# Decoder layer on one core: the second half of a segment's attention issued inside the next segment, and the division of the probabilities on VectorE

## The chip, the cores and the metric

One NeuronCore of a Trainium2 chip runs the whole layer in one launch. The metric is the device time of that launch in microseconds (us). Runs of one kernel are compared by their medians.

## The reference

The layer takes 4 batches of 1024 tokens of 256 features (4096 tokens in all). Cut to what matters:

```python
def attn(seq, g, w_qkv, w_out, pm):          # 16 heads of 64, segments of 128 tokens, 16 memory keys
    x = seq * rsqrt(mean(seq * seq) + eps) * g
    q, k, v = split(x @ w_qkv.T); q, k = rope(q), rope(k)
    # per segment: k, v get 16 memory rows in front; query i sees the memory and keys <= i
    attn = softmax(where(mask, q @ k.T / 8, -1e30))          # 128 x 144 a head
    return (attn @ v) @ w_out.T
x = layernorm(x + attn(x, ...))
x = layernorm(x + cross_attention(x, ctx, ...))   # 16 heads of 16, 77 context rows a batch
x = layernorm(x + moe(x, ...))                    # 8 experts, 2 chosen per token, one shared expert
```

## The kernel before

The program has two parts, one after the other. The first, `self_attention`, does the self-attention of 32 segments of 128 tokens and, beside it, the cross-attention and the router of tiles of 512 tokens (four segments, `NB`). The second, `experts`, does the mixture of experts. The change is in the first part alone.

Each engine runs through one list of steps, `ATTENTION`, made once by `attention_steps`. Every engine takes its own part of each step, in that order, and waits on semaphores for the others; no engine reorders its steps. So a wait in one step holds up everything behind it on that engine. The steps of one segment s are:

- `x` 0, 1: TensorE transposes the input block; ScalarE writes the high f16 half and VectorE the low half of `x_transposed_split`.
- `p` 0 to 5: six matmuls (a three-pass f16 product, 512 columns each) make 512 columns of q, k or v in a PSUM slot. For `p` 0 to 3 VectorE multiplies by cosine and sine (three operations into `rot_cos` and `rot_sin`) and GpSimd adds the two into `roped`; for `p` 4 and 5 ScalarE writes `values`.
- `r` 0 to 3: TensorE transposes `roped`; ScalarE copies to `q_transposed` or `k_transposed`.
- `s` 0 to 3: the scores of four heads, into the one pair of PSUM banks `ps_s`; VectorE reduces them to `score_bias`, then ScalarE takes four exponentials into `probs`, with their sums. Only then may the next `s` start on TensorE (ring `rs` with one slot).
- `n` 0 to 3: VectorE takes the reciprocal of four heads' sums; before the change GpSimd multiplies `probs` (128x512) and then the memory columns into `mem_probs` (128x64).
- `t` 0 to 3: TensorE transposes four heads' `probs`; ScalarE copies them to `probs_transposed`. `m` 0, 1 do the same for `mem_probs`.
- `a`: TensorE multiplies probabilities and values into two PSUM slots; ScalarE and VectorE write the high and low halves of `heads_out_transposed_split`, which the rows of the profile call ads_out_transposed_split.
- `y` 0, 1 (written `z` in the old table): the output projection; VectorE adds it to the input block in `x_then_y`.

The order inside a segment is written by hand in `ORDER`; `BEFORE` is that of the prologue. In the old order `x`, `p` and `r` belong to the next segment, `y` to the one before, and `s`, `n`, `t`, `m`, `a` to the segment itself. All steps but `s` share six PSUM slots (`ps_work`), taken round in the order of use.

`cross_steps` gives the steps of a tile's cross-attention and router from the table `LAYER`, in which a dot is a place where a piece of other work fits; `mixed` spreads the segments' steps of the next tile over the dots. The `ss` and `sr` steps (squares and root for the RMS norm), `load` (the DMA of a tile's input), and `wl`, `wc`, `wx` (splitting expert weights, one part a segment) are put at fixed positions of a segment.

Of the kernel before, what the change touches and what calls it, by code (L numbers as in the profile page):

```python
# [13 lines left out]
P = 128  # L14
# [41 lines left out]
BEFORE = "w0 x0 x1 g w1 p0 w2 p1 w3 p2 r0 w4 p3 r1 w5 p4 r2 p5 r3 wo".split()  # L56
ORDER = "g x0 x1 s0 z0 p0 n0 s1 z1 p1 t0 n1 s2 r0 p2 t1 n2 s3 m0 r1 p3 t2 n3 p4 r2 t3 m1 r3 p5 a0".split()


def segment_steps(s):  # L60

    n = s + 1
    for step in BEFORE if s < 0 else ORDER:
        kind, k = step[0], step[1:]
        if kind == "w":
            yield ("w", len(CHUNKS) if k == "o" else int(k))
        elif kind == "g":
            if n < SEGS:
                yield ("gain", n)
        elif kind in "xpr":  # L70
            if n < SEGS:
                yield (kind, n, int(k))
        elif kind == "z":
            if s > 0:
                yield ("y", s - 1, int(k))
        else:
            yield (kind, s, int(k))
# [5 lines left out]
LAYER = (". . . . . . . n1s0 . n1s1 . n1a . n1r0 . n1r1 . n1r2 . n1n . . . tx0 . tx1 . . cq0 . cq1 . . cs00 . . cs01 . . cs10 . . ce0 cs11 . . "  # L83
# [43 lines left out]
def attention_steps():  # L127

    work = [("load", 0), ("ss", 0, 0), ("ss", 0, 1), ("ss", 0, 2), ("ss", 0, 3)]
    for step in segment_steps(-1):  # L130
        work += [("sr", 0, 0), ("sr", 0, 1), ("sr", 0, 2), step] if step[0] == "gain" else [step]
    for T in range(TILES):
        own = []
        for b in range(NB):
            steps = list(segment_steps(T * NB + b))
            if T + 1 < TILES:
                if b == 0:
                    steps = [("load", T + 1)] + steps
                if b < 2:
                    steps = steps[:9] + [("ss", T + 1, 2 * b)] + steps[9:18] + [("ss", T + 1, 2 * b + 1)] + steps[18:]  # L140
                if b == 2:
                    steps = steps[:6] + [("sr", T + 1, 0)] + steps[6:11] + [("sr", T + 1, 1)] + steps[11:16] + [("sr", T + 1, 2)] + steps[16:]
            m = T * NB + b - 3
            if 0 <= m < 3 * E:
                steps = [("wl", m)] + steps[:16] + [("wc", m)] + steps[16:]
            if 0 <= m - 1 < 3 * E:
                steps = steps[:3] + [("wx", m - 1)] + steps[3:]
                if m < 3 * E:
                    steps = steps[1:4] + [steps[0]] + steps[4:]
            own += steps  # L150
        if T + 1 == TILES:
            own += [("y", SEGS - 1, 0), ("y", SEGS - 1, 1)]
        work += mixed(list(cross_steps(T - 1)), [[step] for step in own]) if T else own
    return work
# [725 lines left out]
def self_attention(nc, c):  # L880
# [6 lines left out]
    with ExitStack() as ctx:  # L887
# [28 lines left out]
        xT = sb("x_transposed_split", [P, 2, KD, SEG], F16)  # L916
# [106 lines left out]
        def _(pool):  # L1023
# [8 lines left out]
            for step in ATTENTION:  # L1032
# [802 lines left out]
```

## Time and profile before

| what | value |
|---|---|
| median of 3 runs | 1706.45 us (1689.18 to 1715.66) |
| the profiled execution's own time | 1703.7 us |
| span of its profile, first to last instruction | 1701.5 us |
| mean granted TensorE clock | 0.939 |
| first part of the program (attention), about | 0 to 1210 us |
| second part (experts), about | 1210 to 1701 us |

Busy time is the sum of the instructions' durations. Neighbouring instructions of one engine can overlap a little, so sums of durations are slightly high. "Idle" of an instruction is the time in which its engine had nothing to do just before it, and the releaser is what ended it. PE is TensorE, DVE VectorE, ACT ScalarE, POOL GpSimd.

### The profile page before, as it was taken

How to read it: one execution, taken by the hardware profiler on the slowest of the kernel's cores; microseconds unless marked ns; L12 is line 12 of the kernel's file. 1: busy time of each engine (PE TensorE's matmuls, PEld its weight loads, DVE VectorE, ACT ScalarE, POOL GpSimd, SP SyncE). 2: the span in 40 equal slices, each digit the busy share in tenths (PEclk: the TensorE clock that was granted, in tenths of full speed). 3: DMA queues.
4: the chain of work that ended last, by engine and by line, in shares of the span. 5: the costliest groups of instructions: out<-in, count | busy, mean ns of one | idle time of the engine just before them, and what ended most of it. 6: DMA issues, size and time to landing. Idle time of an engine off the chain costs nothing. (4 is left out here: it accounts for less than half of the span.)

```text
span 1701.5 us, 30160 instructions
## 1 busy us (share of the span) xinstructions
PE 1432.0 (84%) x10360; PEld 1003.3 (59%) x10360; DVE 908.2 (53%) x2391; ACT 838.0 (49%) x2365; POOL 610.8 (36%) x631
## 2 busy tenths in 40 slices
PE   3988898888889888888888898889668899999975
PEld 1555565566557556655565576567436677766743
DVE  5455455645656455565645445554234454466465
ACT  3545554555555454545456555555225544444422
POOL 1434433443453334334425433343235042231070
PEclk9999999989999898999999999999689999999987
DMA  6070001100100110010001001000571253344241
GB/s 188 2 267 20 19 20 61 37 20 31 51 19 19 61 37 12 27 62 20 19 19 61 19 19 57 27 10 24 183 268 62 69 189 130 105 144 146 91 131 43
DMA packets 101536, 118.60 MB, mean 70 GB/s; under 512 B 17942, under 2 KB 90179, under 8 KB 101392
## 3 DMA queue, kind: packets, MB, share of 16 engines
q1 hardware_dynamic: 81376, 75.80, 13.8%
q10 hardware_dynamic: 13872, 24.09, 4.4%
q0 software_dynamic: 6144, 16.79, 3.0%
q8 instruction: 91, 1.49, 0.4%
q14 instruction: 53, 0.43, 0.1%
HBM read 64.61 MB, written 52.04 MB: 69 GB/s over the span
## 5 line engine op out<-in xcount | busy, mean ns | idle before, releaser
L1037 POOL TENSOR_TENSOR roped<-rot_cos,rot_sin 128x512 f32<-128x512 f32 x128 | 165.6, 1293 | 460.5 <-DVE rot_sin L1224 460.5
L1096 PE MATMUL ps_work<-w_qkv_split,x_transposed_split 128*128 128x512 f16 x1152 | 301.1, 400 | 26.3 <-DVE x_transposed_split L1209 17.8
L1348 ACT ACTIVATE probs<-ps_s,score_bias 128x144 f32<-128x144 f32 x512 | 187.5, 379 | 260.4 <-DVE score_bias L1228 260.0
L1096 PEld LDWEIGHTS ps_work<-w_qkv_split,x_transposed_split 128*128 128x128 f16 x1152 | 116.7, 103 | 142.3 <-issue 56.3
L1124 PE MATMUL ps_work<-identity,probs 128*128 128x128 f32 x512 | 86.2, 295 | 100.3 <-POOL probs L1046 99.5
L1221 DVE TENSOR_TENSOR rot_cos<-ps_work,rope_scaled 128x512 f32<-128x512 f32 x128 | 88.2, 689 | 120.0 <-PE ps_work L1096 112.7
L1046 POOL TENSOR_TENSOR probs<-probs,sum_reciprocal 128x512 f32<-128x512 f32 x128 | 133.1, 1040 | 48.9 <-DVE sum_reciprocal L1235 48.9
L1124 PEld LDWEIGHTS ps_work<-identity,probs 128*128 128x128 f32 x512 | 61.6, 150 | 136.7 <-issue 129.2
L536 POOL TENSOR_TENSOR x_scores<-x_scores,x_max 128x1232 f32<-128x1232 f32 x32 | 72.3, 2259 | 172.6 <-DVE x_max L723 172.6
L1525 POOL DMA_INDIRECT x_scores<-values_by_expert,pair_place x64 | 62.2, 971 | 179.2 <-DMA values_by_expert<-pairs_out 128.1
L1240 DVE SCALAR_TENSOR_TENSOR ads_out_transposed_split<-ps_work,ads_out_transposed_split 128x512 f16<-128x512 f32 x64 | 44.2, 691 | 148.4 <-ACT ads_out_transposed_split L1364 147.3
L1228 DVE TENSOR_REDUCE score_bias<-ps_s 128x4 f32<-128x576 f32 x128 | 95.2, 744 | 51.7 <-PE ps_s L1118 51.2
L1625 DVE SCALAR_TENSOR_TENSOR silu_gate<-ps_m,silu_gate 128x352 f32<-128x352 f32 (+2 forms) x102 | 57.2, 561 | 121.2 <-PE ps_m L1589 60.7
L1359 ACT COPY probs_transposed<-ps_work 128x512 f32<-128x512 f32 x128 | 76.1, 595 | 86.5 <-PE ps_work L1124 86.4
L1714 ACT ACTIVATE silu_gate<-ps_m 128x352 f32<-128x352 f32 (+2 forms) x102 | 50.3, 493 | 109.9 <-PE ps_m L1552 71.5
L1348 ACT ACTIVATION_READ_ACCUMULATOR probs<-ps_s,score_bias 128x1 f32 x512 | 104.2, 204 | 0.0
L1118 PE MATMUL ps_s<-k_transposed,q_transposed 64*128 64x144 f32 x1024 | 103.7, 324 | 0.0
L1156 PE MATMUL ps_work<-w_out_split,ads_out_transposed_split 128*128 128x256 f16 x768 | 95.9, 275 | 0.5 <-DVE ads_out_transposed_split L1240 0.5
L1608 PE MATMUL ps_m<-w_down_split,x_then_y 128*128 (+1 forms) x702 | 90.0, 273 | 5.8 <-DVE pairs_transposed_split L1658 4.4
L1118 PEld LDWEIGHTS ps_s<-k_transposed,q_transposed 64*128 64x128 f32 x1024 | 74.9, 198 | 33.2 <-issue 33.2
L1589 PE MATMUL ps_m<-w_gate_split,pairs_transposed_split 128*128 x468 | 83.6, 315 | 8.0 <-ACT pairs_out L1753 7.2
L624 PE MATMUL ps_work<-ctx_v_blocks,x_probs_transposed 128*128 128x136 f32 x560 | 75.8, 294 | 13.0 <-ACT x_probs_transposed L861 12.9
(230 smaller groups left out, 3042.4 us busy)
## 6 DMA issues: line engine op xcount, KB each, us to landing
expert_split<-expert_weights_split ACTq DMA_DIRECT2D x27, 384.0 KB, 2.6
tokens_by_expert<-zero_rows SPq DMA_DIRECT2D x2, 4992.0 KB, 25.6
x_then_y<-tokens_by_expert SPq DMA_DIRECT2D x78, 128.0 KB
values_by_expert<-pairs_out SPq DMA_DIRECT2D x78, 128.0 KB
x_then_y<-in_x SPq DMA_DIRECT2D x8, 512.0 KB, 4.5
x_rows<-x_heads_then_x SPq DMA_DIRECT2D x8, 512.0 KB, 2.8
x_split_rows<-x_transposed_split SPq DMA_DIRECT2D x8, 512.0 KB, 2.9
x_split_loaded<-x_split_rows SPq DMA_DIRECT2D x8, 512.0 KB, 6.4
```

The source lines that it names most:

```text
L1037: pool.tensor_tensor(roped[:, k, :, :].rearrange("p h (s j) -> p s h j", s=2), rot_a[:, k % 2, :].rearrange("p (s h j) -> p s h j", s=2, h=8),
L1046: pool.tensor_tensor(prob[:, heads, 0:SEG], prob[:, heads, 0:SEG], bcast(rc[:, heads], 2, SEG), ALU.mult).then_inc(s_norm, 1)
L1096: ins = pe.matmul(at, xT[:, zx, h, :], wqkv[:, zw, h, ch * 512:(ch + 1) * 512], start=(h == 0 and z == 0), stop=(h == KD - 1 and z == 2))
L1118: ins = pe.matmul(ps_s[:, z, p * NK:(p + 1) * NK], qT[half, cur, 2 * k + p, :], kt[half, cur, 2 * k + p, :], start=False, stop=(p == 1))
L1124: ins = pe.transpose(at[:, h * P:(h + 1) * P], prob[:, 4 * k + h, 0:SEG], ident[:, :])
L1156: ins = pe.matmul(at[:, 0:D], oT[:, zo, 4 * k + j, :], wo[:, zw, 4 * (j // 2) + 2 * k + j % 2, :], start=(j == 0 and z == 0), stop=(j == 3 ...
L1221: dve.tensor_tensor(rot_a[:, k % 2, :].rearrange("p (q j) -> p q j", q=16), at.rearrange("p (q j) -> p q j", q=16), bcast(cos, 1, 16), ALU ...
L1228: dve.tensor_reduce(nm[:, 4 * k:4 * k + 4].rearrange("p (h z) -> p z h", z=2), ps_s[:, :, 0:2 * NK].rearrange("p z (h k) -> p z h k", h=2) ...
L1348: ins = act.activation(prob[:, 4 * k + h, :], ps_s[:, h % 2, (h // 2) * NK:(h // 2 + 1) * NK], ACT.Exp, bias=nm[:, 4 * k + h:4 * k + h + 1 ...
L1359: act.copy(pT[:, 4 * k:4 * k + 4, :], at.rearrange("p (h t) -> p h t", h=4)).then_inc(drained, 1)
L1589: ins = pe.matmul(ps_m[:, u % 4, 0:I], xq[:, q % 2, zx, k, :], w_e, start=(k == 0 and p == 0), stop=(k == KD - 1 and p == 2))
L1608: ins = pe.matmul(at[:, 0:D], hQ[0:m, q % 2, zh, n * P:(n + 1) * P], w_t, start=(n == 0 and p == 0), stop=(n == len(IT) - 1 and p == 2))
```

## The change

Three things. First, `ORDER` is new: in the list of segment s, capital letters are steps of segment s-1. `T2 T3 M1 A0 Y0 Y1` (the second half of the transposes of the probabilities, the second memory transpose, the product with the values and the output projection) are now done inside the next segment, and `x` is taken two segments ahead, which doubles the buffer `x_transposed_split`. Second, `n` is done by VectorE alone: behind the reciprocal and a wait for its own semaphore it does the two multiplications that GpSimd did. Third, the cross-attention's steps of a tile are mixed with the steps from just behind `y 1` of its last segment on, and `LAYER` has five dots fewer at its start; a 33rd turn of the loop finishes the last segment. The number of steps of each kind is the same.

```diff
-BEFORE = "w0 x0 x1 g w1 p0 w2 p1 w3 p2 r0 w4 p3 r1 w5 p4 r2 p5 r3 wo".split()
-ORDER = "g x0 x1 s0 z0 p0 n0 s1 z1 p1 t0 n1 s2 r0 p2 t1 n2 s3 m0 r1 p3 t2 n3 p4 r2 t3 m1 r3 p5 a0".split()
+BEFORE = "w0 x0 x1 g w1 p0 w2 p1 w3 p2 r0 w4 p3 r1 w5 p4 r2 p5 r3 wo x0 x1".split()
+ORDER = "g0 T2 s0 p0 n0 p1 T3 s1 M1 p2 r0 n1 A0 s2 t0 r1 p3 Y0 n2 t1 m0 s3 r2 p4 Y1 x0 n3 p5 x1 r3".split()
...
+        n = {"x": s + 2, "p": s + 1, "r": s + 1, "g": s + 1}.get(kind, s - 1 if kind.isupper() else s)
+        if 0 <= n < SEGS:
+            yield ("gain", n) if kind == "g" else (kind.lower(), n, k)
...
-LAYER = (". . . . . . . n1s0 . n1s1 . n1a . n1r0 . n1r1 . n1r2 . n1n . . . tx0 . tx1 . . cq0 . cq1 . . cs00 . . cs01 . . cs10 . . ce0 cs11 . . "
+LAYER = (". . n1s0 . n1s1 . n1a . n1r0 . n1r1 . n1r2 . n1n . . . tx0 . tx1 . . cq0 . cq1 . . cs00 . . cs01 . . cs10 . . ce0 cs11 . . "
...
+        for step in steps:
+            own.append(step)
+            if step[0] == "y" and step[1] % NB == NB - 1 and step[2] == 1:
+                done = step[1] // NB
+                work += mixed(list(cross_steps(done - 1)), [[step] for step in own]) if done > 0 else own
+                own = []
...
-        xT = sb("x_transposed_split", [P, 2, KD, SEG], F16)
+        xT = sb("x_transposed_split", [P, 2, 2, KD, SEG], F16)
...
-                elif kind == "n":
-                    s, k = step[1:]
-                    heads = slice(4 * k, 4 * k + 4)
-                    pool.wait_ge(s_recip, s * 4 + k + 1)
-                    pool.tensor_tensor(prob[:, heads, 0:SEG], prob[:, heads, 0:SEG], bcast(rc[:, heads], 2, SEG), ALU.mult
-                                       ).then_inc(s_norm, 1)
-                    pool.tensor_tensor(pm[:, heads, :], prob[:, heads, SEG:NK], bcast(rc[:, heads], 2, MEM), ALU.mult
-                                       ).then_inc(s_pm, 1)
...
                     dve.reciprocal(rc[:, heads], sums[:, heads]).then_inc(s_recip, 1)
+                    dve.wait_ge(s_recip, s * 4 + k + 1)
+                    dve.tensor_tensor(prob[:, heads, 0:SEG], prob[:, heads, 0:SEG], bcast(rc[:, heads], 2, SEG), ALU.mult
+                                      ).then_inc(s_norm, 1)
+                    dve.tensor_tensor(pm[:, heads, :], prob[:, heads, SEG:NK], bcast(rc[:, heads], 2, MEM), ALU.mult
+                                      ).then_inc(s_pm, 1)
```

TensorE before, in an early segment without cross-attention: from `s` 0 to the first transposes of the probabilities of the same heads (`t` 0, the last row).

```order
L1118 MATMUL ps_s<-k_transposed,q_transposed 128x144 x4
L1156 MATMUL ps_work<-w_out_split,heads_out_transposed_split 128x256 x12
L1096 MATMUL ps_work<-w_qkv_split,x_transposed_split 128x512 x6
L1114 MATMUL ps_s<-causal_mask,identity_bf16 128x288 x2
L1118 MATMUL ps_s<-k_transposed,q_transposed 128x144 x4
L1156 MATMUL ps_work<-w_out_split,heads_out_transposed_split 128x256 x12
L1096 MATMUL ps_work<-w_qkv_split,x_transposed_split 128x512 x6
L1124 MATMUL ps_work<-identity,probs 128x128 x4
```

TensorE now, from `s` 0 on; the lines are two lower than before (L1116 is L1118, L1122 is L1124). The first L1122 is `T3` of the segment before, the last is `t` 0.

```order
L1116 MATMUL ps_s<-k_transposed,q_transposed 128x144 x4
L1094 MATMUL ps_work<-w_qkv_split,x_transposed_split 128x512 x12
L1122 MATMUL ps_work<-identity,probs 128x128 x4
L1112 MATMUL ps_s<-causal_mask,identity_bf16 128x288 x2
L1116 MATMUL ps_s<-k_transposed,q_transposed 128x144 x4
L1126 MATMUL ps_work<-identity,mem_probs 128x128
L1094 MATMUL ps_work<-w_qkv_split,x_transposed_split 128x512 x6
L1100 MATMUL ps_work<-identity,roped 128x128 x4
L1136 MATMUL ps_work<-mem_probs_transposed,mem_v_blocks 128x128 x8
L1145 MATMUL ps_work<-probs_transposed,values 64x128 x16
L1112 MATMUL ps_s<-causal_mask,identity_bf16 128x288 x2
L1116 MATMUL ps_s<-k_transposed,q_transposed 128x144 x4
```

The product with the values (L1136, L1145) now stands between `s` 1 and `s` 2 and the transposes of `t` 0 come behind them; the output projection has moved behind it.

VectorE before, from `s` 0 to `s` 1 of such a segment:

```order
L1228 TENSOR_REDUCE score_bias<-ps_s 128x2x2
L1249 SCALAR_TENSOR_TENSOR x_then_y<-ps_work,x_then_y 128x256
L1221 TENSOR_TENSOR rot_cos<-ps_work,rope_scaled 128x512
L1223 TENSOR_TENSOR rot_sin<-ps_work,rope_scaled 128x256
L1224 TENSOR_TENSOR rot_sin<-ps_work,rope_scaled 128x256
L1235 RECIPROCAL sum_reciprocal<-probs_sum 128x4
L1228 TENSOR_REDUCE score_bias<-ps_s 128x2x2
```

VectorE now, the same stretch, with the division (L1235, L1237) behind the reciprocal:

```order
L1226 TENSOR_REDUCE score_bias<-ps_s 128x2x2
L1219 TENSOR_TENSOR rot_cos<-ps_work,rope_scaled 128x512
L1221 TENSOR_TENSOR rot_sin<-ps_work,rope_scaled 128x256
L1222 TENSOR_TENSOR rot_sin<-ps_work,rope_scaled 128x256
L1233 RECIPROCAL sum_reciprocal<-probs_sum 128x4
L1235 TENSOR_TENSOR probs<-probs,sum_reciprocal 128x4x128
L1237 TENSOR_TENSOR mem_probs<-probs,sum_reciprocal 128x64
L1219 TENSOR_TENSOR rot_cos<-ps_work,rope_scaled 128x512
L1221 TENSOR_TENSOR rot_sin<-ps_work,rope_scaled 128x256
L1222 TENSOR_TENSOR rot_sin<-ps_work,rope_scaled 128x256
L1226 TENSOR_REDUCE score_bias<-ps_s 128x2x2
```

Two multiplications and a second `p` now stand ahead of the reduction of `s` 1.

## Rows read from the trace of the kernel before

**Rows 1.** The page's first part: busy time, share of the span, instructions.
```profile
PE 1432.0 (84%) x10360; PEld 1003.3 (59%) x10360; DVE 908.2 (53%) x2391; ACT 838.0 (49%) x2365; POOL 610.8 (36%) x631
```

**Rows 2.** Windows: prologue, attention stage, experts; busy time, granted clock, DMA share, GB/s.
```profile
core 0: us, PE busy (x) PEld busy (x) DVE busy (x) ACT busy (x) POOL busy (x), PEclk, DMA share, GB/s
60.00:1210.00 1150.00, 990.47 (x7387) 695.64 (x7385) 625.66 (x1653) 612.94 (x1854) 453.17 (x469) 0.94 0.12 39
```

**Rows 3.** Waits of PE, 60 to 1210 us: total, times, longest.
```profile
PE ps_work L1124 <- POOL probs L1046: 97.9, 61, 4.1
PE ps_s L1114 <- ACT probs L1348: 16.8, 24, 1.9
PE ps_work L624 <- ACT x_probs_transposed L861: 12.9, 7, 3.3
PE ps_work L1096 <- DVE x_transposed_split L1209: 9.2, 6, 1.9
...
PE ps_work L1156 <- DVE ads_out_transposed_split L1240: 0.5, 1, 0.5
```

**Rows 4.** Groups of instructions, whole span: count, busy us, mean ns, idle before.
```profile
L1046 POOL TENSOR_TENSOR probs<-probs,sum_reciprocal 128x512 f32<-128x512 f32 x128 | 133.1, 1040 | 48.9 <-DVE sum_reciprocal L1235 48.9
L1037 POOL TENSOR_TENSOR roped<-rot_cos,rot_sin 128x512 f32<-128x512 f32 x128 | 165.6, 1293 | 460.5 <-DVE rot_sin L1224 460.5
L1639 DVE TENSOR_TENSOR hidden_shared<-silu_gate,hidden_shared 128x512 f16<-128x512 f32 x16 | 10.9, 681 | 0.0
L812 DVE TENSOR_TENSOR place_times_choice<-place,chosen 128x128 f32<-128x128 f32 x4 | 1.8, 447 | 0.1
```

**Rows 5.** Timeline of PE, 723 to 727 us: start, us, first of each step.
```profile
723.97 1.46 PE L1096 MATMUL ps_work<-w_qkv_split,x_transposed_split 128*128 128x512 f16 x6
725.27 0.60 PE L1124 MATMUL ps_work<-identity,probs 128*128 128x128 f32 x4
725.71 0.41 PE L1114 MATMUL ps_s<-causal_mask,identity_bf 128*128 128x288 bf16 x2
...
726.74 0.66 PE L1102 MATMUL ps_work<-identity,roped 128*128 128x128 f32 x4
```

**Rows 6.** Timeline of PE, 711 to 719 us: product with the values, then the output projection.
```profile
711.44 1.16 PE L1138 MATMUL ps_work<-mem_probs_transposed,mem_v_blocks 64*128 64x128 f32 x16
...
714.43 0.44 PE L1086 MATMUL ps_work<-identity,x_then_y 128*128 128x128 f32 x2
...
722.65 1.49 PE L1156 MATMUL ps_work<-w_out_split,ads_out_transposed_split 128*128 128x256 f16 x12
```

**Rows 7.** Timeline of DVE and POOL, 704 to 706 us.
```profile
704.15 0.41 DVE L1224 TENSOR_TENSOR rot_sin<-ps_work,rope_scaled 128x256 f32<-128x256 f32 x1
704.48 0.17 DVE L1235 RECIPROCAL sum_reciprocal<-probs_sum 128x4 f32<-128x4 f32 x1
...
704.64 1.27 POOL L1037 TENSOR_TENSOR roped<-rot_cos,rot_sin 128x512 f32<-128x512 f32 x1 [2.55 <-DVE rot_sin L1224]
```

**Rows 8.** Timeline of DVE, 615 to 619 us.
```profile
615.36 0.16 DVE L325 TENSOR_TENSOR ln_tmp_b<-ln_rstd 128x4 f32<-128x4 f32 x1
615.56 1.62 DVE L326 SCALAR_TENSOR_TENSOR ln_tmp_b<-ln_tmp_b,ln_tmp_a 128x4 f32<-128x4 f32 x1
617.21 1.19 DVE L327 SCALAR_TENSOR_TENSOR ln_rstd<-ln_tmp_b,ln_rstd 128x4 f32<-128x4 f32 x1
```

**Rows 9.** Timeline of POOL, the same stretch.
```profile
615.51 1.64 POOL L1052 TENSOR_TENSOR expert_weights_split<-expert_weights,expert_weights_split 128x768 f16<-128x768 f32 x1 [2.85 <-ACT expert_weights L1324]
617.11 1.26 POOL L1037 TENSOR_TENSOR roped<-rot_cos,rot_sin 128x512 f32<-128x512 f32 x1
618.88 1.04 POOL L1046 TENSOR_TENSOR probs<-probs,sum_reciprocal 128x512 f32<-128x512 f32 x1 [0.51 <-DVE sum_reciprocal L1235]
```

**Rows 10.** Windows of 8 us: PE, PEld, DVE, ACT, POOL busy, granted clock.
```profile
616.00:624.00 8.00, 4.58 (x18) 2.40 (x17) 4.78 (x9) 5.43 (x18) 6.22 (x7) 0.79 0.00 0
664.00:672.00 8.00, 6.17 (x23) 4.20 (x25) 0.00 (x0) 2.34 (x6) 1.93 (x3) 0.57 0.01 2
680.00:688.00 8.00, 8.00 (x63) 5.89 (x62) 6.97 (x17) 3.24 (x14) 4.56 (x4) 1.00 0.17 54
```

**Rows 11.** The page's DMA issues: KB each, median us from issue to landing.
```profile
x_then_y<-in_x SPq DMA_DIRECT2D x8, 512.0 KB, 4.5
```

More of the change, by code:

```diff
@@ L48 @@
 QKV_X, QKV_W, OUT_X, OUT_W = 16.0, 64.0, 16.0, 64.0
-BEFORE = "w0 x0 x1 g w1 p0 w2 p1 w3 p2 r0 w4 p3 r1 w5 p4 r2 p5 r3 wo".split()
-ORDER = "g x0 x1 s0 z0 p0 n0 s1 z1 p1 t0 n1 s2 r0 p2 t1 n2 s3 m0 r1 p3 t2 n3 p4 r2 t3 m1 r3 p5 a0".split()
+BEFORE = "w0 x0 x1 g w1 p0 w2 p1 w3 p2 r0 w4 p3 r1 w5 p4 r2 p5 r3 wo x0 x1".split()
+ORDER = "g0 T2 s0 p0 n0 p1 T3 s1 M1 p2 r0 n1 A0 s2 t0 r1 p3 Y0 n2 t1 m0 s3 r2 p4 Y1 x0 n3 p5 x1 r3".split()
 def segment_steps(s):
[L62 to L77, printed above, removed]
+    if s < 0:
+        first = True
+        for step in BEFORE:
+            kind, k = step[0], step[1:]
+            if kind == "w":
+                yield ("w", len(CHUNKS) if k == "o" else int(k))
+            elif kind == "g":
+                yield ("gain", 0)
+            elif kind == "x":
+                yield ("x", 0 if first else 1, int(k))
+                first = first and k == "0"
+            else:
+                yield (kind, 0, int(k))
+        return
+    for step in ORDER:
+        kind, k = step[0], int(step[1:])
+        n = {"x": s + 2, "p": s + 1, "r": s + 1, "g": s + 1}.get(kind, s - 1 if kind.isupper() else s)
+        if 0 <= n < SEGS:
+            yield ("gain", n) if kind == "g" else (kind.lower(), n, k)
 CONTEXT = "ck . cv . cb0 . cb1 . cb2 . cb3 .".split()
-LAYER = (". . . . . . . n1s0 . n1s1 . n1a . n1r0 . n1r1 . n1r2 . n1n . . . tx0 . tx1 . . cq0 . cq1 . . cs00 . . cs01 . . cs10 . . ce0 cs11 . . "
+LAYER = (". . n1s0 . n1s1 . n1a . n1r0 . n1r1 . n1r2 . n1n . . . tx0 . tx1 . . cq0 . cq1 . . cs00 . . cs01 . . cs10 . . ce0 cs11 . . "
          "ca00 . ca01 . ca02 . ce1 cs20 . cw0 . cs21 . . ca10 . ca11 . ca12 . ce2 cs30 . cw1 . cs31 . . "
@@ L131, in attention_steps @@
         work += [("sr", 0, 0), ("sr", 0, 1), ("sr", 0, 2), step] if step[0] == "gain" else [step]
[L132 to L153, printed above, removed]
+    own = []
+    for s in range(SEGS + 1):
+        T, b = divmod(s, NB)
+        steps = list(segment_steps(s))
+        if T + 1 < TILES:
+            if b == 0:
+                steps = [("load", T + 1)] + steps
+            if b < 2:
+                steps = steps[:9] + [("ss", T + 1, 2 * b)] + steps[9:18] + [("ss", T + 1, 2 * b + 1)] + steps[18:]
+            if b == 2:
+                steps = steps[:6] + [("sr", T + 1, 0)] + steps[6:11] + [("sr", T + 1, 1)] + steps[11:16] + [("sr", T + 1, 2)] + steps[16:]
+        m = s - 3
+        if 0 <= m < 3 * E:
+            steps = [("wl", m)] + steps[:16] + [("wc", m)] + steps[16:]
+        if 0 <= m - 1 < 3 * E:
+            steps = steps[:3] + [("wx", m - 1)] + steps[3:]
+            if m < 3 * E:
+                steps = steps[1:4] + [steps[0]] + steps[4:]
+        for step in steps:
[3 more added lines that the diff above has]
+                work += mixed(list(cross_steps(done - 1)), [[step] for step in own]) if done > 0 else own
+                own = []
     return work
@@ L1095, in _ @@
                         for z, (zx, zw) in enumerate(PASSES):
-                            ins = pe.matmul(at, xT[:, zx, h, :], wqkv[:, zw, h, ch * 512:(ch + 1) * 512],
+                            ins = pe.matmul(at, xT[:, s % 2, zx, h, :], wqkv[:, zw, h, ch * 512:(ch + 1) * 512],
                                             start=(h == 0 and z == 0), stop=(h == KD - 1 and z == 2))
@@ L1208, in _ @@
                     dve.wait_ge(s_xhi, n * KD + k + 1)
-                    dve.scalar_tensor_tensor(out=xT[:, 1, k, :], in0=at[:, 0:P], scalar=QKV_X, in1=xT[:, 0, k, :],
+                    dve.scalar_tensor_tensor(out=xT[:, n % 2, 1, k, :], in0=at[:, 0:P], scalar=QKV_X, in1=xT[:, n % 2, 0, k, :],
                                              op0=ALU.mult, op1=ALU.subtract).then_inc(drained, 1)
@@ L1327, in _ @@
                     act.wait_ge(*rw.full(use))
-                    act.activation(xT[:, 0, k, :], at[:, 0:P], ACT.Copy, scale=QKV_X).then_inc(s_xhi, 1)
+                    act.activation(xT[:, n % 2, 0, k, :], at[:, 0:P], ACT.Copy, scale=QKV_X).then_inc(s_xhi, 1)
                 if kind == "p" and step[2] >= 4:
```

## The prediction

> **What bounds the kernel now.** I read the busy shares first [rows 1]. TensorE is busy 84% of the span and nothing else is above 53%, so TensorE is the engine to look at, and the question is what its idle time waits for. The change touches the attention stage alone, so the next view is that stage by itself [rows 2]: in 1150 us TensorE is busy 990 and idle 160. The busy time stays, since the number of steps is the same; the prize is in the 160. VectorE is busy 626 of the 1150 (54%), GpSimd 453. Then the waits of TensorE in that stage [rows 3]. One wait holds 61% of all the idle time: the transposes of the probabilities wait for GpSimd's division, 97.9 us in 61 waits. Next come the scores that wait for the exponentials (16.8) and the projection that waits for the split input (9.2). The first eleven waits make nearly all of the 160; those of the cross-attention (12.9 the longest of them) are not touched by the change.
>
> Why that wait is there can be seen in one place. GpSimd does a division in 1.04 us, but in order, and often behind an addition of 1.29 or a split of expert weights of 1.64 [rows 4, 9]. At 615 us it does the split, the addition and then the division, which ends near 620; TensorE had stood idle 3.4 us by then.
>
> **The change part by part.**
>
> The distance. The new order puts other work between a division and the transposes that read it. The steps of TensorE cost, from one start to the next: a projection 1.30, four transposes 0.44, a score step 1.03 [rows 5], the product with the values 3.0 and half of the output projection 1.3 [rows 6]. Before, between the scores `s` 0 and the transposes `t` 0 stand two projections, two halves of the output projection and a score step, 6.2 us, of which the exponentials and GpSimd's queue use up all. Now, from `n` 0 on, there stand p1, T3, s1, M1, p2, r0, A0 and s2: 1.30 + 0.44 + 1.03 + 0.14 + 1.30 + 0.44 + 3.0 + 1.03 = 8.7 us. For n1 the same count (A0, s2, t0, r1, p3, Y0) gives 7.5, for n2 (t1, m0, s3, r2, p4, Y1, x0, p5, x1, r3) 6.6, for n3 5.9. A division now costs VectorE about 1.1 us, and 2.4 if it is blocked (below). So this wait should go whole: -97.9 us. The split input is taken two segments ahead into a second buffer: -9.2. Between one score step and the next stand now 3.0, 4.9, 4.1 and 5.5 us of other work, where the old order has 2.6 ahead of s1 and 2.2 ahead of s3, both short of the reduction and the four exponentials (together some 2.4). I take half of the 16.8: -8. Together -115.
>
> The division on VectorE. No row shows it there. The nearest is a 128x512 operation with both inputs in SBUF, 0.681 us; for 128x64 the bounds are 0.15 and 0.447, and about 0.22 goes between [rows 4]. With 0.04 for the wait on its own semaphore that is 0.94 us, 128 times: 120 us more for VectorE, and 170 less for GpSimd.
>
> The blocking. This is what speaks against the change. At 615.56 a VectorE operation on 4 elements a lane takes 1.62 us, where its neighbour with the same shape takes 0.16; it ends 0.03 us behind GpSimd's split. The next one takes 1.19 and ends with GpSimd's addition [rows 8, 9]. Both read two tensors in SBUF. So an operation of VectorE that reads two SBUF tensors stands still while GpSimd works. The new division is such an operation, and it is placed badly: three of four stand right behind a `p`, whose end starts GpSimd's addition. The addition starts 0.08 us behind VectorE's last rotation, while the reciprocal still runs [rows 7], so it wins the race and the division waits for up to its 1.27 us. For 96 divisions I take 0.9 each, 86 us; the bounds are 0 and 128 x 1.27 = 163. In the notes called the Trainium skill, the page "SBUF — State Buffer", section "Who interferes with whom", has the rule behind this: a DVE instruction with two SBUF inputs contends with a GpSimd instruction that reads SBUF, and the loser is blocked for the whole of the other's instruction. The trace agrees (1.62 and 1.19 us). By the rule as it stands every division behind an addition pays, and VectorE gets the 86 us; if the rule did not hold here it would get none, and the sum below would be 15 us lower.
>
> What of it reaches TensorE. VectorE goes from 626 to 626 + 120 + 86 = 832 us in a stage of some 1055: 79%. The division delays what is queued behind it on VectorE: the reduction of the next scores, with the exponentials and the next score step behind that, and the rotations, which free PSUM slots. Of the 206 added us I let a sixth be seen: before, at 54% busy, the waits of TensorE that go back to VectorE and ScalarE in this chain are 16.8 + 9.2 = 26 us on 626, or 4%, and I take four times that share at 79%: +35. The bounds are 0 and all (206, more with full blocking).
>
> The load. From the third tile on, the load of a tile now waits for the second norm of an earlier one only a few steps ahead of the first step that reads it (`ss` on ScalarE). The load takes 4.5 us to land [rows 11]; between them stand about 5 us of steps. I give 1 us for each of five tiles, +5 (bounds 0 and 5 x 4.5 = 23). GpSimd and SP lose nothing: SP is moved past no transfer that it did not wait for anyway.
>
> The clock. The mean granted clock of the stage is 0.94 [rows 2]; with levels of 1.2 and 2.4 GHz that is 12% of 1150 us, 138 us, at the lower one. The windows with low clock are those in or behind idle stretches (0.79 with the 3.4 us wait in it, 0.57), and full ones have 1.00 [rows 10]. With all of it back, 86% of 138 us would be done in half the time: -59. Idle time about halves, so I take a third of that: -20.
>
> Sum for the profiled execution: 1703.7 - 115 + 35 + 5 - 20 = 1609 us. The median of the runs shown is 0.2% above that execution, so no correction is made. The tail of the stage (a 33rd turn with only the second half of a segment) has the same steps at its end as before and gets nothing.
>
> **The rivals.**
>
> VectorE takes the place of GpSimd (slower). Every `n` has 0.94 + 1.27 = 2.2 us of new VectorE time ahead of the reduction of the next scores, and 124 of them would be 274 us. It decides once more than 55% of that (151 us) lands on TensorE, since 1704 - 115 + 151 = 1740 is 2% above before. At two thirds the time is 1704 - 115 + 183 = 1772. For it: the place behind `p` 0, where the slack ahead of s1 is only 3.0 - 2.4 = 0.6 us. Against it: the slack ahead of s2, s3 and the next s0 is 2.5, 1.7 and 3.1 us, and VectorE catches up within a segment.
>
> The waits change place (no difference). The transposes no longer wait, but the score steps and PSUM slots do, for some 100 us: 1704 - 115 + 100 = 1689. That needs about half of the added VectorE time on the path. For it: a step list that no engine may reorder, where VectorE at 79% and ScalarE have to meet TensorE 20 times a segment. Against it: before, the 54% left only 26 us.
>
> The clock comes back whole. With the idle time gone TensorE stays at 2.4 GHz nearly throughout: 1704 - 115 - 59 + 15 = 1545. Against it: the cross-attention's own waits (12.9 us and others up to 4.7 at once) stay, and each is followed by a stretch of low clock.
>
> **How the numbers follow.** Forecast 66%, whole clock 12%, waits change place 15%, VectorE takes over 7%. What a measurement of this kernel can tell from no change is about 2%: 1672 to 1740 us. So faster 0.78, within 0.15, slower 0.07. Around 1609 the unknown terms (blocking and its share 0 to 70, clock 0 to -59, scores 0 to -17) give 1570 to 1650. To leave no more than 2 in 10 outside, the range reaches toward both neighbours: 1560 to 1680.
>
> **What would show it right or wrong.** In the profile after, the wait of the transposes (now L1122) should be under 15 us in all, now ended by VectorE. The division (L1235) should show a mean well over 0.69 us, about 1.3 to 1.6, with many near 1.9 that end with a GpSimd addition. VectorE should be busy 800 to 850 us in the stage, GpSimd some 170 us less. TensorE's waits for exponentials or for PSUM slots should sum to under 60. The stage should end near 1115 and the experts' part should stay at 490. The granted clock should rise from 0.94 to 0.95 or 0.96. Waits of TensorE on the score steps of 100 us or more, each with VectorE in a division before, would make the prediction wrong; so would a division of 0.69 us throughout, for the blocking.

## The result and the profile after

The changed kernel takes 1735.5 us (median of 4 runs, 1730.2 to 1736.9) against 1709.0 us (4 runs, 1689.2 to 1715.7). The ratio of the runs is 1.0185, 95% interval [1.0112, 1.0259]; the two medians alone give 1.0155. So it is slower, by 1.5 to 1.9%; the interval lies above 1 and reaches from 1.1 to 2.6%. 1609 us had been forecast, and the time lies outside the range of 1560 to 1680.

The windows view of the profile after. The first row is the attention stage, which now ends at 1243.9 us (the last start of the output projection, below), 36 us later than before; the columns are those of [rows 2].

```profile
60.00:1243.90 1183.90, 1004.04 (x7411) 721.02 (x7408) 784.82 (x1903) 611.57 (x1867) 300.09 (x219) 0.92 0.12 37
```

The view of the output projection's line (count, durations in ns, first and last start):

```profile
L1154 PE MATMUL ps_work<-w_out_split,ads_out_transposed_split x768: 269/273/421, 87.5 to 1243.9; 128*128 128x256 f16 x192
```

Before, the stage ended at 1208.0 and the experts' part took 493.5 us of the span; now it takes 1734.6 - 1243.9 = 490.7. So the whole loss lies in the attention stage. VectorE went from 624 to 785 us there, GpSimd from 453 to 300, as the move of the division says.

The waits of TensorE after, 60 to 1245 us, which answer to [rows 3] (L1122 is the old L1124, L1112 the score step, L1136 the start of the product with the values, L590 and L618 belong to the cross-attention):

```profile
PE ps_work L1136 <- ACT mem_probs_transposed L1358: 61.0, 16, 8.2
PE ps_work L618 <- ACT x_scores L862: 16.8, 4, 5.3
PE ps_work L590 <- ACT x_then_y L366: 11.9, 10, 6.2
PE ps_work L630 <- ACT x_probs_transposed L867: 11.3, 10, 2.5
PE ps_s L1112 <- ACT k_transposed L1341: 11.0, 15, 1.5
PE ps_s L1112 <- ACT probs L1351: 10.4, 10, 1.9
...
PE ps_work L1122 <- DVE probs L1235: 0.9, 1, 0.9
```

The wait that the change aims at is gone: 97.9 us in 61 waits have become 0.9 us. In its place stands a wait that was nearly absent (2.1 us before): the product with the values waits 61.0 us for the copy of the memory probabilities. Two more have grown. The steps of the cross-attention and the router (lines 567 to 674) wait 76.4 us in all, where the same steps (lines 561 to 668) waited 30.0 before. And the score steps wait 11.0 us in 15 waits for the copy of `k_transposed`; in the new order only `T2` stands between `r3` and the next `s0`. This wait is found in every kernel with the new order below (9.3 to 11.2 us) and in neither with the old.

All waits of this view sum to 156.5 us before and 178.8 after, and TensorE's busy time rose from 990 to 1004 us at a clock of 0.92 in place of 0.94. 22 + 14 = 36 us, the whole difference.

The groups of the page, the divisions and GpSimd's addition ([rows 4] has the old ones):

```profile
L1043 POOL TENSOR_TENSOR roped<-rot_cos,rot_sin 128x512 f32<-128x512 f32 x128 | 168.1, 1313 | 456.9 <-DVE rot_sin L1222 456.8
...
L1235 DVE TENSOR_TENSOR probs<-probs,sum_reciprocal 128x512 f32<-128x512 f32 x128 | 155.8, 1217 | 4.4
```

A division that is not blocked takes 0.69 us, the mean is 1.22: 128 x 0.53 = 67 us of VectorE's time were spent blocked in it. Laid beside GpSimd's timeline, 43 of them fall under its additions alone, 19 in eleven divisions under a subtraction of the cross-attention (L542, mean 2.26 us), and the other 5 under an addition with a subtraction or a split of expert weights.

One division of the second kind and what it held up, from the timelines of GpSimd, VectorE and TensorE:

```profile
378.32 2.25 POOL L542 TENSOR_TENSOR x_scores<-x_scores,x_max 128x1232 f32<-128x1232 f32 x1 [8.00 <-DVE x_max L729]
378.36 2.75 DVE L1235 TENSOR_TENSOR probs<-probs,sum_reciprocal 128x512 f32<-128x512 f32 x1
381.17 0.28 DVE L1207 SCALAR_TENSOR_TENSOR x_transposed_split<-ps_work,x_transposed_split 128x128 f16<-128x128 f32 x1
381.60 0.79 PE L610 MATMUL ps_work<-ctx_k_blocks,xq_transposed 64*128 64x308 f32 x4 [2.56 <-DVE x_transposed_split L1207]
```

The small VectorE operation behind the division reads a PSUM slot that the cross-attention's scores need next, so TensorE waits 2.56 us. Such a wait for this operation comes three times, 7.6 us in all; in e1 and e5 below, with the division on GpSimd, it is not among the waits.

The longest of the sixteen waits at A0, seen from four engines (start, duration, engine and line). The timeline of TensorE:

```profile
651.72 0.76 PE L1116 MATMUL ps_s<-k_transposed,q_transposed 64*128 64x144 f32 x8
652.41 0.33 PE L1126 MATMUL ps_work<-identity,mem_probs 128*128 128x128 f32 x1
652.58 1.46 PE L1094 MATMUL ps_work<-w_qkv_split,x_transposed_split 128*128 128x512 f16 x6
653.87 0.60 PE L1100 MATMUL ps_work<-identity,roped 128*128 128x128 f32 x4
662.64 1.65 PE L1136 MATMUL ps_work<-mem_probs_transposed,mem_v_blocks 64*128 64x128 f32 x12 [8.17 <-ACT mem_probs_transposed L1358]
```

That of VectorE in the same stretch:

```profile
652.30 1.77 DVE L1235 TENSOR_TENSOR probs<-probs,sum_reciprocal 128x512 f32<-128x512 f32 x1
...
656.16 1.26 DVE L332 SCALAR_TENSOR_TENSOR ln_tmp_b<-ln_tmp_b,ln_tmp_a 128x4 f32<-128x4 f32 x1
...
657.85 0.76 DVE L1226 TENSOR_REDUCE score_bias<-ps_s 128x4 f32<-128x576 f32 x1
```

That of ScalarE:

```profile
658.64 0.38 ACT L1351 ACTIVATE probs<-ps_s,score_bias 128x144 f32<-128x144 f32 x1 [6.83 <-DVE score_bias L1226]
...
660.08 2.07 ACT L366 ACTIVATE x_then_y<-x_then_y,ln_shift,ln_rstd 128x256 f32<-128x256 f32 x4
662.04 0.26 ACT L1358 COPY mem_probs_transposed<-ps_work 128x128 f32<-128x128 f32 x1
```

That of GpSimd:

```profile
652.26 1.26 POOL L1043 TENSOR_TENSOR roped<-rot_cos,rot_sin 128x512 f32<-128x512 f32 x1 [12.88 <-DVE rot_sin L1222]
656.14 1.26 POOL L1043 TENSOR_TENSOR roped<-rot_cos,rot_sin 128x512 f32<-128x512 f32 x1 [2.62 <-DVE rot_sin L1222]
```

The reader should follow one small copy. TensorE finishes s1 at 652.5 and transposes the memory probabilities (M1) right behind it; the copy of 0.26 us that A0 needs could run at 652.8, when the transpose is done. But on ScalarE it stands behind the exponentials of s1. These wait for VectorE's reduction of s1, which stands behind the division of n0 (1.77 us, blocked by GpSimd's addition from 652.26 to 653.52), the rotation of p1 and a norm's chain with another blocked operation (1.26 in place of 0.16). The reduction starts at 657.85, 5.4 us behind the scores, the exponentials at 658.64, then a norm's scaling of 2.07 us, and the copy comes at 662.04. TensorE had reached A0 at 654.5 and stood 8.17 us.

Three of the sixteen are of this kind, with a norm on both engines (8.1, 8.2 and 8.1 us). The others are of 1.0 to 5.1 us. Most come where little stands between s1 and A0. In fifteen of the 32 segments other steps of the cross-attention stand there too, the distance is 3.2 us or more, and TensorE does not wait.

### The profile page after: what moved, and what is told of

It is laid out like the page before. It is cut to its first block and busy times, and to the rows that moved or that the text cites. A ratio compares the mean times of both kernels' runs of the same rounds, so it can differ in the third digit from the quotient of the medians.

```text
span 1734.6 us, 30152 instructions
## 1 busy us (share of the span) xinstructions
PE 1444.9 (83%) x10360; PEld 1027.7 (59%) x10360; DVE 1070.5 (62%) x2647; ACT 836.9 (48%) x2367; POOL 452.2 (26%) x375
## 5 line engine op out<-in xcount | busy, mean ns | idle before, releaser
L1094 PE MATMUL ps_work<-w_qkv_split,x_transposed_split 128*128 128x512 f16 x1152 | 293.3, 396 | 18.8 <-DVE x_transposed_split L1207 8.9
L1235 DVE TENSOR_TENSOR probs<-probs,sum_reciprocal 128x512 f32<-128x512 f32 x128 | 155.8, 1217 | 4.4
L542 POOL TENSOR_TENSOR x_scores<-x_scores,x_max 128x1232 f32<-128x1232 f32 x32 | 72.3, 2260 | 212.3 <-DVE x_max L729 212.3
L1136 PE MATMUL ps_work<-mem_probs_transposed,mem_v_blocks 64*128 64x128 f32 x512 | 48.5, 343 | 64.6 <-ACT mem_probs_transposed L1358 61.0
L1116 PE MATMUL ps_s<-k_transposed,q_transposed 64*128 64x144 f32 x1024 | 99.4, 314 | 0.0
L1362 ACT COPY probs_transposed<-ps_work 128x512 f32<-128x512 f32 x128 | 76.4, 597 | 46.7 <-PE ps_work L1122 44.2
L630 PE MATMUL ps_work<-ctx_v_blocks,x_probs_transposed 128*128 128x136 f32 x560 | 81.7, 308 | 18.8 <-ACT x_probs_transposed L867 11.3
L1050 POOL TENSOR_TENSOR expert_weights_split<-expert_weights,expert_weights_split 128x768 f16<-128x768 f32 x27 | 45.0, 1668 | 179.9 <-ACT expert_weights L1327 179.9
L630 PEld LDWEIGHTS ps_work<-ctx_v_blocks,x_probs_transposed 128*128 128x128 f32 x560 | 77.3, 214 | 23.7 <-DVE rot_sin L1222 11.6
```

Source lines behind the costliest of these rows:

```text
L542: pool.tensor_tensor(x, x, bcast(c.mx[:, t % 2, :].rearrange("p (g h) -> p g h", g=KD), 3, NCTX), ALU.subtract).then_inc(c.s_sub, 1)
L630: ins = pe.matmul(at[:, g * OG:(g + 1) * OG], c.pT[:, t % 2, g * NCH + ch, :], c.vbd[:, g, ch, :], start=(ch == 0), stop=(ch == NCH - 1))
L1094: ins = pe.matmul(at, xT[:, s % 2, zx, h, :], wqkv[:, zw, h, ch * 512:(ch + 1) * 512], start=(h == 0 and z == 0), stop=(h == KD - 1 and z ...
L1116: ins = pe.matmul(ps_s[:, z, p * NK:(p + 1) * NK], qT[half, cur, 2 * k + p, :], kt[half, cur, 2 * k + p, :], start=False, stop=(p == 1))
L1235: dve.tensor_tensor(prob[:, heads, 0:SEG], prob[:, heads, 0:SEG], bcast(rc[:, heads], 2, SEG), ALU.mult).then_inc(s_norm, 1)
```

## The experiments

All ratios are to the kernel before, run on the same chip: e1 to e4 on one, e5 to e8 on a second, e9 and e10 on a third. A difference in us below is the difference of two ratios times 1709; taken from the medians it comes out up to 9 us otherwise, and each ratio is uncertain by 0.4 to 0.7% (7 to 12 us). "Stage end" is the last start of the output projection in the run's profile, "waits" the sum of all waits of TensorE from 60 us to there, "VectorE" its busy time there.

| kernel | median us | ratio, 95% interval | stage end | waits | VectorE | clock |
|---|---|---|---|---|---|---|
| before | 1708.7 | 1 | 1208.0 | 156.5 | 624 | 0.94 |
| changed | 1735.5 | 1.0185 [1.0112, 1.0259] | 1243.9 | 178.8 | 785 | 0.92 |
| e1 new order, division on GpSimd | 1658.1 | 0.9711 [0.9646, 0.9776] | 1158.6 | 130.8 | 631 | 0.95 |
| e2 old order, division on VectorE | 1763.3 | 1.0315 [1.0245, 1.0384] | 1272.2 | 191.4 | 808 | 0.93 |
| e3 changed, M1 ahead of s1 | 1676.0 | 0.9813 [0.9761, 0.9864] | 1181.1 | 133.3 | 776 | 0.95 |
| e4 changed, short additions | 1677.7 | 0.9819 [0.9759, 0.9880] | 1179.3 | 143.3 | 717 | 0.95 |
| e5 e1 and e3 together | 1609.2 | 0.9394 [0.9355, 0.9434] | 1119.8 | 94.6 | 629 | 0.96 |
| e6 e3, division behind the next reduction | 1662.5 | 0.9701 [0.9658, 0.9743] | 1169.1 | 120.4 | 742 | 0.94 |
| e7 e1, reductions added on VectorE | 1687.0 | 0.9847 [0.9801, 0.9894] | 1191.2 | 149.5 | 714 | 0.94 |
| e8 e1, short additions | 1622.8 | 0.9485 [0.9445, 0.9524] | 1121.8 | 107.7 | 600 | 0.96 |
| e9 e5, four dots more behind the norm | 1638.0 | 0.9616 [0.9570, 0.9663] | 1142.9 | 114.2 | 646 | 0.95 |
| e10 e5, LAYER of before | 1631.8 | 0.9574 [0.9524, 0.9623] | 1136.5 | 99.4 | 638 | 0.95 |

Two theories stood at the start. Theory A: the order itself makes a queue on ScalarE, in which the copy for A0 stands behind the exponentials. Theory B: VectorE, with the division and blocked by GpSimd, is what is late.

**e1.** The order alone: the kernel after with the division back where it was.

```diff
+                elif kind == "n":
+                    s, k = step[1:]
+                    heads = slice(4 * k, 4 * k + 4)
+                    pool.wait_ge(s_recip, s * 4 + k + 1)
+                    pool.tensor_tensor(prob[:, heads, 0:SEG], prob[:, heads, 0:SEG], bcast(rc[:, heads], 2, SEG), ALU.mult
+                                       ).then_inc(s_norm, 1)
+                    pool.tensor_tensor(pm[:, heads, :], prob[:, heads, SEG:NK], bcast(rc[:, heads], 2, MEM), ALU.mult
+                                       ).then_inc(s_pm, 1)
...
-                    dve.wait_ge(s_recip, s * 4 + k + 1)
-                    dve.tensor_tensor(prob[:, heads, 0:SEG], prob[:, heads, 0:SEG], bcast(rc[:, heads], 2, SEG), ALU.mult
-                                      ).then_inc(s_norm, 1)
-                    dve.tensor_tensor(pm[:, heads, :], prob[:, heads, SEG:NK], bcast(rc[:, heads], 2, MEM), ALU.mult
-                                      ).then_inc(s_pm, 1)
```

> The changed kernel with the division put back on GpSimd (steps, order and buffers as changed). Theory A (queue): the product with the values (A0) waits for the copy of the second memory transpose (M1), which stands on ScalarE behind the exponentials of s1; this is in the order, not in the division, so most of the 61 us of wait at L1136 stay: 35 to 55 us, ratio to before 0.985 to 1.01. Theory B (blocking): VectorE, blocked by GpSimd's additions, is what is late; then the wait at L1136 falls under 20 us and the ratio is 0.96 to 0.975.

2.9% faster than before. The waits of TensorE in this run, 60 to 1210 us (L1144 is the product with the values):

```profile
PE ps_work L1144 <- ACT mem_probs_transposed L1361: 47.8, 16, 7.9
PE ps_work L618 <- ACT x_scores L862: 14.6, 4, 5.1
```

Both theories are half right: the wait at A0 stays at 47.8 us without any division on VectorE (A's number), and the time falls to where B had put it. The new order is good and the division on VectorE costs 1.0185 - 0.9711 = 4.7%, some 80 us.

On TensorE's side the stage is 85 us shorter than in the changed kernel. Of these, 48 are waits: 15 at A0 (64.4 to 49.4 with all releasers), 25 at the cross-attention's steps (76.4 to 51.7) and 8 elsewhere. The other 37 are busy time (1004 to 967 us), at a clock of 0.95 in place of 0.92.

**e2.** The division alone: the kernel before with the same lines moved from GpSimd to VectorE.

> The kernel before with only the division moved to VectorE; order as before. Theory A: no harm from the division as such beyond what VectorE's chain has in slack; the transposes now wait for VectorE, where a division ends sooner behind its reciprocal (0.7 to 1.9 us against GpSimd's 1.04 plus its queue): ratio 0.98 to 1.01. Theory B: the added 160 us of VectorE fall into the old order's short distances and the ratio is 1.02 or more.

3.2% slower, as B expected. Its waits of TensorE, 60 to 1210 us (L1116 is the transposes, L1106 the score step):

```profile
PE ps_work L1116 <- DVE probs L1229: 65.2, 37, 4.7
PE ps_s L1106 <- ACT probs L1345: 50.7, 51, 2.5
```

In the old order the transposes wait a third less (65.2 against 97.9 us), but the score steps wait 50.7 us in place of 16.8, as they would if the division held up the next reduction. The two halves of the change, -2.9% and +3.2% when taken singly, would add up to about nothing; together they give +1.9%, as the division costs 4.7% in the new order.

**e3.** One pair swapped in the changed kernel.

```diff
-ORDER = "g0 T2 s0 p0 n0 p1 T3 s1 M1 p2 r0 n1 A0 s2 t0 r1 p3 Y0 n2 t1 m0 s3 r2 p4 Y1 x0 n3 p5 x1 r3".split()
+ORDER = "g0 T2 s0 p0 n0 p1 T3 M1 s1 p2 r0 n1 A0 s2 t0 r1 p3 Y0 n2 t1 m0 s3 r2 p4 Y1 x0 n3 p5 x1 r3".split()
```

> The changed kernel with one pair swapped in ORDER: T3 M1 s1 for T3 s1 M1, so that the copies that A0 waits for stand ahead of the exponentials of s1 on ScalarE. Theory A: the wait at the product with the values goes from 61 us to under 15, and the kernel is 35 to 60 us faster than the changed one: ratio to before 0.98 to 0.995. Theory B: VectorE stays as late as it is and the wait turns up at s2 (L1112, for the exponentials): ratio to before 1.01 to 1.02.

3.7% faster than the changed kernel by two steps in another order. The waits of TensorE, 60 to 1210 us:

```profile
PE ps_s L1112 <- ACT probs L1351: 18.5, 17, 1.8
PE ps_work L590 <- ACT x_then_y L366: 17.1, 9, 6.9
...
PE ps_work L1136 <- issue: 6.4, 7, 1.9
```

At A0 8.0 us are left (these 6.4 and 1.6 for the copy) of 64.4, and the score steps wait 8 us more than in the changed kernel; the cross-attention's waits stay (76.8 against 76.4). Both the wait and the ratio came out as theory A had put them. That A0 waited for the queue on ScalarE is thereby shown.

**e4 and e8.** GpSimd's additions cut to one head of eight, once with the division on VectorE (e4), once on GpSimd (e8). The rotated q and k of seven heads of eight stay zero, so this part of the computation is left out.

```diff
+            pool.memset(roped[:, :, 1:8, :], 0.0).then_inc(s_roped, 1)
...
-                        roped[:, k, :, :].rearrange("p h (s j) -> p s h j", s=2),
-                        rot_a[:, k % 2, :].rearrange("p (s h j) -> p s h j", s=2, h=8),
-                        rot_b[:, k % 2, :].rearrange("p (s h j) -> p s h j", s=2, h=8),
+                        roped[:, k, 0:1, :].rearrange("p h (s j) -> p s h j", s=2),
+                        rot_a[:, k % 2, :].rearrange("p (s h j) -> p s h j", s=2, h=8)[:, :, 0:1, :],
+                        rot_b[:, k % 2, :].rearrange("p (s h j) -> p s h j", s=2, h=8)[:, :, 0:1, :],
```

> The changed kernel with GpSimd's addition cut to one head of eight (the other seven heads of q and k stay zero, so this part of the attention is left out). The addition falls from 1.27 us to about 0.3 and can block a division only so long. Theory A: the division's mean falls from 1.22 to about 0.85, some 45 us less of VectorE, and a third of that shows: ratio to before 1.00 to 1.01. Theory B: the whole loss is the blocking: ratio 0.97 or less.

> Control for e4: the kernel of e1 (division on GpSimd) with GpSimd's additions cut to one head of eight, the same work left out as in e4. With nothing of VectorE's division to block, the gain shows what shorter additions give by themselves: 0 to 15 us against e1 (ratio 0.962 to 0.971) if e4's 58 us were blocking, 40 us or more if they were a shorter rotation chain.

The groups of e4 (the mean of the division was 1217 ns with full additions):

```profile
L1235 DVE TENSOR_TENSOR probs<-probs,sum_reciprocal 128x512 f32<-128x512 f32 x128 | 117.5, 918 | 4.4
L1043 POOL TENSOR_TENSOR roped<-rot_cos,rot_sin 128x64 f32<-128x64 f32 x128 | 47.1, 368 | 479.1 <-DVE rot_sin L1222 479.0
```

The division loses 0.30 us of its blocked time when the additions lose 0.95, and the kernel gains 1.0185 - 0.9819 = 3.7%, between what the two theories had expected. But e8 gains 0.9711 - 0.9485 = 2.3% over e1 with nothing of a division to block, against an expectation of under 1%. So of e4's 63 us about 39 come from shorter additions by themselves (in e8 VectorE's busy time fell from 631 to 600 us, nearly all of it in the small operations of the norms and the router; the rotation's chain is shorter too, and these two are not told apart), and some 24 from the division. This 24 is a difference of four ratios and rough. Without the control, e4 would have been read as 63 us of blocking.

**e7.** The same amount of VectorE work as the division, of a kind with one input, at the same place in the kernel of e1.

```diff
+        spare = sb("spare", [P, 8])
...
+                    dve.tensor_reduce(spare[:, 0:4], prob[:, heads, 0:SEG], AX.X, ALU.max)
+                    dve.tensor_reduce(spare[:, 4:8], prob[:, heads, SEG:NK], AX.X, ALU.max)
                     dve.reciprocal(rc[:, heads], sums[:, heads]).then_inc(s_recip, 1)
```

> The kernel of e1 (new order, division on GpSimd) with two reductions over probs (128x512 and 128x64, one SBUF input each, result unused) put ahead of each reciprocal on VectorE: the same amount of work as the division, about 0.9 us each and 115 us in all, at the same place, but of a kind that GpSimd should not block. If pure work in that place is the price, the time goes from 0.971 to 1.005 or more of before; if blocking is most of it, to 0.985 to 0.995. Reductions with a constant duration would show that one SBUF input is not blocked.

The view of one tile, durations in ns as lowest, median, highest:

```profile
L1242 DVE TENSOR_REDUCE spare<-probs x128: 648/676/687, 47.6 to 1179.4; 128x4 f32<-128x512 f32 x128
```

The same view of the changed kernel's division:

```profile
L1235 DVE TENSOR_TENSOR probs<-probs,sum_reciprocal x128: 691/1101/2754, 48.1 to 1232.7; 128x512 f32<-128x512 f32 x128
```

The reduction, with one input in SBUF, never takes more than 0.687 us; the division, with two, takes up to 2.75. This added 0.9847 - 0.9711 = 1.4%, 23 us for 113 us of work (29 by the medians), just under what was expected if blocking is most of the price.

**e6.** The division on VectorE as in e3, each moved behind the reduction of the next scores. This line takes the place of e3's ORDER:

```diff
+ORDER = "g0 T2 s0 N3 p0 p1 T3 M1 s1 n0 p2 r0 A0 s2 n1 t0 r1 p3 Y0 t1 m0 s3 n2 r2 p4 Y1 x0 p5 x1 r3".split()
```

> Division on VectorE, M1 ahead of s1, and each division moved in ORDER to stand right behind the reduction of the next scores instead of right behind a p (s1 n0, s2 n1, s3 n2, next s0 n3). If the price of the division is mostly in what it holds up (the reduction behind it, and the time it stands blocked behind GpSimd's addition), the mean of the division falls from 1.19 us to under 1.0 and the ratio from 0.981 to 0.965 or less. If the sum of VectorE's time is what counts, it stays at 0.975 to 0.985.

The group of the division in this run's page:

```profile
L1235 DVE TENSOR_TENSOR probs<-probs,sum_reciprocal 128x512 f32<-128x512 f32 x128 | 119.6, 934 | 4.4
```

The division's mean fell from 1.19 (in e3) to 0.93 us, and the ratio from 0.981 to 0.970 with intervals that do not overlap; it did not reach the 0.965 expected. Of the waits, 20.9 us are now at the transposes, whose distance is shorter. The place is worth some 19 us net of that, about a quarter of what the other engine is worth (72 us, e3 against e5).

**e5.** e1 and e3 together.

> New order, division on GpSimd, and M1 ahead of s1. Theory A (queue on ScalarE ahead of A0) and theory B (added VectorE time) are by now both held to be at work, 59 and 77 us when undone singly. If they are two separate waits, this kernel loses the 48 us of wait at A0 of e1 as well: ratio to before 0.945 to 0.96. If they are the same wait seen twice (VectorE late makes ScalarE late makes A0 late), it is no faster than e1: 0.965 to 0.975.

The two longest waits of TensorE that are left, 60 to 1210 us:

```profile
PE ps_s L1120 <- ACT probs L1354: 18.2, 17, 1.8
PE ps_work L590 <- ACT x_then_y L366: 13.8, 7, 5.3
```

6.1% faster than before, better than was expected. e1 takes 4.7% off the changed kernel and e3 3.7%, both together 7.9%: two causes, nearly independent. Of the stage's 94.6 us of waits, 49.7 are now at the cross-attention's steps and 28.9 at the score steps, 10.7 of these for the copy of `k_transposed`.

**e9 and e10.** Two trials at the table LAYER, both on e5.

> The kernel of e5 with four more dots in LAYER between the first norm (n1n) and the transposes that read it (tx). In e5 TensorE waits 13.8 us there (L590). If that wait is simply too short a distance, it goes to under 4 us and the ratio to before from 0.939 to 0.932 or so; if other places get as much tighter, nothing is gained (0.935 to 0.945).

> The kernel of e5 with the table LAYER of before (seven dots at its start in place of two). It shows what that part of the change gives beside the new ORDER: 0 to 10 us against e5 (ratio 0.939 to 0.945) if the dots only shift work, over 20 us if the norm's late start is what they cure.

Both are slower than e5, e9 by 2.2% and e10 by 1.8% (1.8% and 1.4% by the medians). Neither of the two outcomes that had been expected of e9 came. In e9 the wait at L590 is nearly gone (0.3 us), but A0 waits 28.2 us over all releasers where it waited 5.6 in e5, and the score steps 37.2 in place of 28.9: so the distance gained at one place was lost at others, most of it at A0. With the old table (e10) the norm's wait is 18.2 us in place of 13.8 and A0's is 20.0, and TensorE's busy time is 976 us in place of 964. So the new LAYER helped. e10's loss is above the 20 us that were expected if the norm's late start were what the new table cures, but only 4.4 us of it stand at the norm. That `x` is taken two segments ahead was not tried by itself.

## Why the prediction was wrong

The distance to the transposes: right in mechanism and size. -97.9 us were forecast, 97.0 were found. The split input likewise: no wait of the projections for it is left, though the same VectorE operation now ends 7.6 us of waits at the cross-attention's scores. The score steps wait 10.4 us for the exponentials in place of 16.8, -6.4 where -8 was forecast, but 11.0 for the copy of `k_transposed`, a distance that was not counted.

What took their place is the step that failed first. The section on distances counted what stands between a division and its transposes and between one score step and the next, but not what stands between A0 and the copies that release it. TensorE has M1, p2 and r0 between s1 and A0, 0.14 + 1.30 + 0.44 = 1.9 us (2.0 in the trace). On ScalarE the copy of M1 stands behind the exponentials of s1, and from the end of s1 the reduction, the exponentials and the copy need 0.76 + 1.5 + 0.26 = 2.5 us even when no engine is late. So this pair is short by construction wherever no step of the cross-attention stands between, and there a lateness of VectorE is added to it. The first four segments, which have no cross-attention, show both parts: A0 waits 0.8, 3.8, 0.8 and 1.2 us with the division on GpSimd (e1), and 2.2, 5.0, 2.9 and 3.1 us with it on VectorE. The rival "the waits change place" had the right form but the wrong places (score steps and PSUM slots), and its price of 100 us was applied once, where this wait (61 us) and the price of the division came together.

A premise failed with it: that the waits of the cross-attention are not touched by the change. They rose from 30.0 to 76.4 us; in e1 they are 51.7 us, so about half of the rise comes with the order and the new mixing and half with the division. The forecast of the waits was 156.5 - 115 + 35 = 76.5 us and 178.8 were found. Of the 102 us between, A0 makes 62 and the cross-attention 46, and the rest is 6 us the other way.

The division's work and the blocking: the sizes were high by a quarter, and their share on the path was far too low. VectorE gained 785 - 624 = 161 us where 206 were forecast (120 of work and 86 of blocking; in the trace 128 x 0.91 = 116 us of work, 67 of blocking in the division and 16 in the memory part, less 22 that the other operations take less, most of them small ones of the norms, and what neighbours overlap). The mean of a division was 1.22 us, under the 1.3 to 1.6 that the prediction named. The blocking sits where it said, but not in three of four: by place the means are 1.52 (n0), 1.19, 1.05 and 1.10 us (n3). Only n0 and n1 stand right behind a rotation in the list of VectorE; Y0 stands ahead of n2. By the rule of the Trainium skill that the prediction weighed ("SBUF — State Buffer", section "Who interferes with whom"), a DVE instruction with two SBUF inputs contends with GpSimd and one with at most one, outside the 2-port modes, does not. The trace agrees on both: up to 2.75 us for the division, never over 0.687 for the reductions of e7. But "a sixth is seen" was a guess from an average: e1 shows some 80 of the 161 us, half of it. 23 us are work as such, if the reductions of e7 stand for it, and some 24 the additions' blocking of the division (e4 less e8). The remaining 33 or so are not resolved by a run. With short additions the division is still at 0.92 us, 29 us above its unblocked time in all, 19 of them under the subtraction L542; and VectorE's lateness and A0's short distance act together. The average busy share of 66% (785 of 1184) did not show this, since a late operation costs TensorE time wherever a short distance hangs on it.

The clock: forecast to rise, since idle time would fall. Idle time rose and the clock fell to 0.92, so that 20 us forecast as a gain became 14 us of added busy time. In the kernels where the waits fell most it rose: 0.95 with 131 us of waits, 0.96 with 95 and 108. The relation is loose, as e6 has 0.94 with 120 us and e2 0.93 with 191.

The load: forecast +5. In the profile after ScalarE waits for it 4.1 us in three waits, and before there was no such wait. What of it reaches TensorE no run shows.

The rival that ended slower named this mechanism (the division ahead of the next reduction) and gave it 7%. It needed 151 us on the path for 2%; the kernel came near that with some 80, since the rest of the loss came from the order, in no term of the sum.

In time, 1735 - 1609 = 126 us were missed. The division cost some 80 us where 35 were in the sum, which is 45. The order alone (e1) gained 49 us where 115 - 5 + 20 = 130 were in it, which is 81; of these the A0 pair makes 54 (e1 against e5).

With both taken away (e5) the stage's waits are 94.6 us in place of 156.5 and the time is 1609.2 us; this is the forecast's number, for another kernel, one without the two things that it had under-priced or not seen. The match is in part chance: the forecast had 35 us in it for a division on VectorE, which e5 does not have, and waits of 76.5 us.

## What to carry to other kernels

When work is moved to give one wait more distance, count the distance of every step that was moved, on each engine that releases it: a short copy on a second engine is as late as whatever stands ahead of it in that engine's list, and swapping two neighbours (M1 and s1) was worth 3.7%. Count also the steps of other work that are mixed in: their waits rose by 46 us here, though only their places in the list had changed. Before moving an operation to a faster engine, ask what is queued behind it there; here a division that VectorE does in 0.69 us against GpSimd's 1.04 cost 4.7%. Once the distance was there, GpSimd's division was early enough: in e1 TensorE waits for it 1.2 us in all. An ablation that makes one thing shorter needs its control in the kernel without the suspect: some 39 of e4's 63 us were there without any division on VectorE.

## What the runs showed of the hardware

An operation of VectorE with two inputs in SBUF can be held until GpSimd's operation ends: a 4-element operation of 0.16 us took 1.26 (656.16, ending within 0.02 us of GpSimd's addition), and a 128x512 division of 0.69 took up to 2.75, beside a GpSimd operation of 2.25. A reduction with one SBUF input at the same place was never held (0.648 to 0.687 us in 128). One input alone is no safeguard, though. In the changed kernel an integer TENSOR_SCALAR on 4 elements, which takes 0.17 us elsewhere, was held to the end of an addition:

```profile
103.99 1.26 POOL L1043 TENSOR_TENSOR roped<-rot_cos,rot_sin 128x512 f32<-128x512 f32 x1 [2.02 <-DVE rot_sin L1222]
104.02 1.26 DVE L327 TENSOR_SCALAR rms_tmp_b<-rms_tmp_a 128x4 int32<-128x4 int32 x1
```

Cutting GpSimd's additions from 1.28 to 0.33 us gave 2.3% in a kernel in which GpSimd was busy only 41% of the stage, which had not been expected.
